# Two entry norms of the first half's tokens made within the experts' last slots, and the recurrent stage begun with its time norm

**Trace summary.** One profiled execution on the slowest core, in us unless ns is written; L12 is line 12 of the kernel. 1 busy time (PEld: TensorE's weight loads), 2 busy tenths in 40 slices (PEclk: granted clock), 3 DMA queues, 4 the chain that ended last, 5 costly groups with the idle time before them and its releaser, 6 DMA issues. The chain is left out here.

```text
span 574.9 us, 8232 instructions; the slowest of 8 cores (563.7 to 574.9 us)
## 1 busy us (share of the span) xinstructions
PE 504.7 (88%) x2660; PEld 340.8 (59%) x2660; DVE 421.2 (73%) x787; ACT 320.0 (56%) x570; POOL 274.4 (48%) x322
## 2 busy tenths in 40 slices
PE   7869999999999889799999998788878878787987
PEld 5625534343444457588888685576555556564976
DVE  2766799967416359778898776879798797888735
ACT  4302345664387677356566455677576666664444
POOL 5001232432157455558999965527438446364010
PEclk9957999997599999899999999999999999899999
DMA  5245350202022384163556312200010003000000
GB/s 121 87 144 108 92 117 16 62 3 76 5 57 84 71 183 131 33 165 124 165 161 169 111 55 59 61 1 14 6 43 14 6 12 84 2 0 1 1 1 10
DMA packets 27926, 38.17 MB, mean 66 GB/s; under 512 B 6466, under 2 KB 17840, under 8 KB 27440
## 3 DMA queue, kind: packets, MB, share of 16 engines
q1 hardware_dynamic: 27052, 36.46, 23.9%
q10 hardware_dynamic: 832, 1.18, 0.8%
HBM read 33.85 MB, written 2.49 MB: 63 GB/s over the span
## 5 line engine op out<-in xcount | busy, mean ns | idle before, releaser
L932 ACT ACTIVATE pt<-psum 128x1024 f32<-128x1024 f32 (+3 forms) x96 | 76.1, 810 | 85.2 <-PE psum L797 84.7
L1043 DVE TENSOR_REDUCE part_max<-psum 128x1 f32<-128x512 f32 (+3 forms) x152 | 90.6, 655 | 25.3 <-PE psum L774 20.3
L127 PEld LDWEIGHTS psum<-ident,centre 128*128 128x128 f32 x450 | 60.7, 205 | 18.3 <-issue 15.9
L771 PE MATMUL psum<-ka,qa 72*128 72x512 bf16 (+3 forms) x192 | 62.2, 376 | 7.9 <-DMA ka<-rows_k 6.8
L127 PE MATMUL psum<-ident,centre 128*128 128x128 f32 x450 | 65.4, 294 | 4.0 <-DVE identb L292 4.0
L991 ACT ACTIVATE va_g<-psum 128x512 f32<-128x512 f32 x66 | 39.4, 599 | 48.9 <-PE psum L871 47.2
L722 POOL TENSOR_SCALAR_AFFINE_SELECT pt<-pt 128x256 f32<-128x256 f32 x64 | 26.3, 414 | 75.3 <-ACT pt L932 74.9
L1441 POOL TENSOR_TENSOR kf<-relu 128x256 f32<-128x256 f32 x52 | 41.9, 828 | 38.2 <-ACT relu L1735 37.7
L797 PE MATMUL psum<-qa,ka 75*128 75x512 bf16 (+3 forms) x192 | 50.0, 344 | 2.0 <-DMA qa<-neg_t 2.0
L869 PE MATMUL psum<-h_hi,moe_hi 128*128 128x512 f32 x116 | 47.5, 409 | 4.6 <-ACT va_g L991 3.4
L771 PEld LDWEIGHTS psum<-ka,qa 72*128 72x128 bf16 x192 | 19.7, 105 | 47.4 <-DVE part_max L1043 32.9
(11 more groups left out here) (311 smaller groups left out, 1187.2 us busy)
## 6 DMA issues: line engine op xcount, KB each, us to landing
qa<-comb_rows SPq DMA_DIRECT2D x64, 256.0 KB, 3.7
moe_raw<-in_moe_w SPq DMA_DIRECT2D x33, 192.0 KB, 2.5
wt_c<-in_channel_w SPq DMA_DIRECT2D x4, 576.0 KB, 3.9
qa<-rows_q SPq DMA_DIRECT2D x9, 192.0 KB
ka<-rows_k SPq DMA_DIRECT2D x9, 192.0 KB
part_od<-acc SPq DMA_DIRECT2D x14, 64.0 KB, 2.1
wmod<-in_L_wmod ACTq DMA_DIRECT2D x2, 384.0 KB, 7.0
rows_q<-part_od SPq DMA_DIRECT2D x2, 384.0 KB, 3.2
```

The lines of the kernel that those rows point to most:

```text
L127: pe.matmul(bank[:, 0:P], G.centre[:, :], G.ident[:, :], start=True, stop=True)
L771: mm = pe.matmul(bank[:, nk * h:nk * (h + 1)], qa[0:ROWS, g, h0 + h, chunk(i, P)], ka[0:ROWS, g, h0 + h, k0:k0 + nk], start=True, stop=Tru ...
L932: act.activation(pt[:, u % 4, :, 0:n], score_bank[u % 2][:, :, 0:n], ACT.Exp, scale=SCALE)\
L1043: dve.tensor_reduce(part_max[:, h0:h0 + heads, slot], bank_of("fill", f)[:, 0:heads * nk].rearrange("p (h n) -> p h n", h=heads), AX_X, AL ...
```

**Starting point.**

| what | value |
|---|---|
| median of 3 runs (lowest to highest) | 573.3 us (572.78 to 575.19) |
| the profiled execution's own time | 576.67 us |
| span of its slowest core | 574.9 us |
| spans of the other seven cores | 563.7 to 569.0 us |
| busy: PE, VectorE, ScalarE, GpSimd | 88%, 73%, 56%, 48% |
| PE busy from 340 to 350 us, in the experts' last slots | 10.00 of 10 us |
| VectorE, ScalarE busy there | 7.76, 4.96 us |
| PE busy from 360 to 365 us, in the entry norms | 3.56 of 5 us |
| granted TensorE clock from 300 to 390 us | 1.00 |
| residual add of 512 tokens after the experts (L1209) | 0.74 us |
| square, logarithm, exponential of 256 tokens on ScalarE | 0.38, 0.46, 0.42 us |
| scaling, bias of 256 tokens on VectorE | 0.48, 0.35 us |

**Task.**

```python
def _layernorm(x, axis=-1, eps=1e-05):            # over the 128 channels
    m = jnp.mean(x, axis=axis, keepdims=True)
    v = jnp.var(x, axis=axis, keepdims=True)
    return (x - m) / jnp.sqrt(v + eps)

x = x + gb * _L0_ffn_ref(...)                     # 64 routed experts and a shared one
# second layer; sa, ca: shift and scale made from its conditioning vector
h = _layernorm(x, axis=-1) * (1 + ca) + sa        # entry norm 1
# inside _L1_attn_ref(h, ...):
x = layernorm(x, ln0_w, ln0_b)                    # entry norm 2
for l in range(4):
    h = layernorm(x, ln1_w[l], ln1_b[l])          # time norm
    hh = time_shift(h)
    xk = h * tmk[l] + hh * (1 - tmk[l])           # xv, xr alike
    k = einsum(xk, Wk[l]); v = einsum(xv, Wv[l]); sr = sigmoid(einsum(xr, Wr[l]))
    x = x + einsum(sr * wkv(time_decay[l], time_first[l], k, v), Wo[l])
    ...                                           # channel mixing, with a norm of its own
```

**Change tried.** The first half's residual add (`finish(0)`) moves to behind slot ENTRY = NS-7. Entry norms 1 and 2 of those 512 tokens are made in one piece of 512 each, spread over the six slots from there and the end of the block; `h` and `r` become one buffer. The recurrent stage starts with the time norm. The second half's entry norm 1 is made beside that. The key, value and receptance weights of the first layer are loaded at the end of the experts' transfers.

```diff
+        ENTRY = NS - 7
 # SyncE, at the end of the experts' transfers
+                sp.dma_start(G.raw_kv[:, :, :], A["time_w"][0, :, 0:2, :]).then_inc(G.a_in, 16)
+                sp.dma_start(G.wr_first[:, :], A["time_w"][0, :, 2, :]).then_inc(G.a_in, 16)
 # TensorE, experts
+                def entry_centre(k):
+                    if k == 0:
+                        pe.wait_ge(comb_kept, 2)
+                        pe.wait_ge(G.x_l0, 1)
+                    else:
+                        pe.wait_ge(G.h_in, 1)
+                    pe.matmul(entry_bank[:, :], G.centre[:, :], (G.x, G.h)[k][:, chunk(0)], start=True, stop=True)\
+                        .then_inc(ln.centred, 1)
+                def entry_variance(k):
+                    pe.wait_ge(ln.squared, n_in + k + 1)
+                    pe.matmul(entry_var[:, :], G.mean[:, :], G.sq[:, k, :], start=True, stop=True).then_inc(ln.variance, 1)
                     gate(n)
                     if n >= LAG:
                         down(n - LAG)
+                    if n == ENTRY + 1:
+                        entry_centre(0)
+                    if n == ENTRY + 2:
+                        entry_variance(0)
+                    if n == ENTRY + 4:
+                        entry_centre(1)
+                    if n == ENTRY + 5:
+                        entry_variance(1)
                     up(n)
 # ScalarE, experts
+                def entry_rstds(k):
+                    load_act_set(nc, act, EXP_LN_SET)
+                    act.wait_ge(ln.variance, n_in + k + 1)
+                    act.wait_ge(ln.scaled, n0 + NC)
+                    act.activation(G.rs[:, k, :], entry_var[:, :], ACT.Ln, bias=G.eps[:, 0:1]).then_inc(ln.logged, 1)
+                    ln_exp(act, G, n_in + k, k)
-                for n in range(NS - CL, NS):
-                    cut_hid(n)
-                load_act_set(nc, act, EXP_LN_SET)
+                    if n == ENTRY + 1:
+                        entry_square(0)
+                    if n == ENTRY + 2:
+                        entry_rstds(0)
+                    if n == ENTRY + 4:
+                        entry_square(1)
+                cut_hid(NS - 2)
+                entry_rstds(1)
+                cut_hid(NS - 1)
 # VectorE, experts
                 for n in range(NS):
+                    if n == ENTRY + 3:
+                        enter(0)
                     mix(n)
                     beside_slot(n)
+                    if n == ENTRY:
+                        finish(0)
                 for n in REST_BY_DVE:
                     if n >= NS - RL:
                         hid_rest(dve, n)
-                finish(0)
+                enter(1)
                 finish(1)
 # TensorE, recurrent stage
-                for q in range(2):
-                    ln_centre(pe, G, n_in + q, G.x[:, chunk(q, CQ)], q, CQ)
-                for q in range(2):
-                    ln_variance(pe, G, n_in + q, q, CQ)
-                mod_centre(0)
-                mod_centre(1)
-                in_centre(0)
-                in_centre(1)
-                mod_var(0)
-                ln_variance(pe, G, ln_in(0), 0, CQ)
-                ln_variance(pe, G, ln_in(1), 1, CQ)
-                mod_var(1)
+                pe.wait_ge(G.r_done, 1)
+                for q in range(2):
+                    time_centre(0, q)
+                mod_centre(0)
+                time_variance(0, 0)
+                mod_centre(1)
+                time_variance(0, 1)
                 for q in range(2):
-                    pe.wait_ge(G.r_done, q + 1)
-                    time_centre(0, q)
-                for q in range(2):
-                    time_variance(0, q)
-                pe.wait_ge(G.h_in, 3)
-                keys(0, 0)
-                pe.wait_ge(G.h_in, 4)
-                keys(0, 1)
+                    mod_var(q)
+                for q in range(2):
+                    pe.wait_ge(mod_logged, q + 1)
+                    keys(0, q)
                 in_centre(2)
                 in_centre(3)
 # ScalarE, recurrent stage
                 square(ln_time(0, 0), 0)
                 square(ln_time(0, 1), 1)
                 log(ln_time(0, 0), 0)
                 rstd(ln_time(0, 0), 0)
+                mod_square(0)
                 log(ln_time(0, 1), 1)
                 rstd(ln_time(0, 1), 1)
+                mod_square(1)
+                mod_rstds(0)
+                mod_rstds(1)
 # VectorE, recurrent stage
-                for q in range(2):
-                    enter(dve, G, n_in + q, q)
                 for j in range(SHARE):
                     link(take_own(x_own, G.x, j))
-                for q in range(2):
-                    enter_ln0(dve, G, ln_in(q), q, G.r_done)
-                enter_mod(0)
-                enter_mod(1)
                 time_scale(0, 0)
                 time_bias(0, 0)
                 time_scale(0, 1)
                 time_bias(0, 1)
+                enter_mod(0)
+                enter_mod(1)
                 peak(0, 0)
```

More of the change, by code:

```diff
@@ L537, in stage_core @@
         n0 = G.ln_count
-        G.ln_count += NC
+        n_in = n0 + NC
+        G.ln_count += NC + 2
         logit_psum, exp_done = mem.sem("logit_psum"), mem.sem("gate_exp")
@@ L556, in stage_core @@
         comb_bank = [G.bank[7], G.bank[6]]
+        entry_bank, entry_var = G.bank[6], G.bank[7]
         y_bank, gate_bank, up_bank = G.bank[0:2], G.bank[2:4], G.bank[4:6]
@@ L1013, in beside_slot, with entry_square @@
                             what(1)
+                def entry_square(k):
+                    act.wait_ge(ln.centred, n_in + k + 1)
+                    act.activation(G.sq[:, k, :], entry_bank[:, :], ACT.Square).then_inc(ln.squared, 1)
+                def entry_rstds(k):
[4 more added lines that the diff above has]
+                    ln_exp(act, G, n_in + k, k)
                 for u in range(NU):
@@ L1202, in _ @@
                     what(0)
-                for n in range(NS):
-                    mix(n)
-                    beside_slot(n)
                 def finish(c):
@@ L1210, in finish, with enter @@
                                              ALU.mult, ALU.add).then_inc(G.x_l0, 1)
+                def enter(k):
+                    into = (G.h[:, chunk(0)], G.r[:, 1:CH + 1])[k]
+                    weight, bias = ((G.mod[:, 1, 1:2], G.mod[:, 1, 0:1]), (G.vec[:, 44:45], G.vec[:, 45:46]))[k]
+                    dve.wait_ge(ln.rstd, n_in + k + 1)
+                    dve.scalar_tensor_tensor(into, entry_bank[:, :], weight, G.rs[:, k, :], ALU.mult, ALU.mult).then_inc(ln.scaled, 1)
+                    dve.wait_ge(ln.scaled, n_in + k + 1)
+                    dve.tensor_scalar(into, into, bias, None, ALU.add).then_inc((G.h_in, G.r_done)[k], 1)
+                for n in range(NS):
+                    if n == ENTRY + 3:
+                        enter(0)
+                    mix(n)
+                    beside_slot(n)
+                    if n == ENTRY:
+                        finish(0)
                 for n in REST_BY_DVE:
@@ L1257, in stage_rwkv @@
         m = Memory(nc, ctx)
-        raw_kv, a_in, c_in, wo_in = m.sb("raw_kv", [P, 2, P]), mem.sem("rw_a_in"), mem.sem("rw_c_in"), mem.sem("rw_o_in")
+        raw_kv, a_in, c_in, wo_in = G.raw_kv, G.a_in, mem.sem("rw_c_in"), mem.sem("rw_o_in")
         wt_a, wt_c = ([m.sb(f"wt_{what}{k}", [P, n, P]) for k in range(2)] for what, n in (("a", 6), ("c", 9)))
@@ L1295, in stage_rwkv @@
         mod_rs = [n2[:, chunk(q, CQ)] for q in range(2)]
-        n_in = G.ln_count
-        n0 = n_in + 4
+        n0 = G.ln_count
         banks = G.psum3
@@ L1359, in ln_in @@
         def ln_in(c):
-            return n0 + c if c >= 2 else n_in + 2 + c
+            return n0 + c
         ln_mid = ln_channel(OWN_UNIT, 0)
@@ L1382, in load_channel_weights @@
                     sp.dma_start(wt_c[l % 2][:, :, :], A["channel_w"][l]).then_inc(c_in, 16)
-                load_time_weights(0)
                 load_out_weights(0)
@@ L1503, in receptance @@
                         pe.wait_ge(G.ln.scaled, last + 1)
-                    pe.matmul(bank[q if u else 4 + q], wt_a[u // 2 % 2][:, WR, :], mix_t[:, q, :], start=True, stop=True)\
+                    pe.matmul(bank[q if u else 4 + q], (wt_a[u // 2 % 2][:, WR, :] if u >= 2 else G.wr_first[:, :]), mix_t[:, q, :], start=True, stop=True)\
                         .then_inc(r_psum, 1)
@@ L1649, in mod_centre @@
                 def mod_centre(q):
-                    pe.matmul(bank[4 + q], G.centre[:, :], G.x[:, chunk(2 + q, CQ)], start=True, stop=True)\
+                    pe.matmul(bank[6 + q], G.centre[:, :], G.x[:, chunk(2 + q, CQ)], start=True, stop=True)\
                         .then_inc(mod_centred, 1)
@@ L1654, in mod_var @@
                     pe.wait_ge(mod_squared, q + 1)
-                    pe.matmul(bank[6 + q], G.mean[:, :], mod_sq[q], start=True, stop=True).then_inc(mod_variance, 1)
```

(56 more changed lines are left out.)

**Estimate beforehand.** The prediction took TensorE to bound the experts' last slots and a chain of three norms the recurrent stage's start. Costs of 5.7 us less 6.7 us gained made -1.0 us: 572.3 us, range 569.8 to 575.3.

**After the run.** Change in run time: +0.59%.

| what | before | after |
|---|---|---|
| median, 20 executions each, in turn on one chip | 572.56 us (569.48 to 577.56) | 577.93 us (571.27 to 583.3) |
| ratio after to before, 95% interval | | 1.0059 (1.003 to 1.0088) |
| spans of the eight cores, profiled execution | 563.7 to 574.9 us | 566.1 to 572.3 us |
| busy: PE, VectorE, ScalarE, GpSimd | 88%, 73%, 56%, 48% | 89%, 73%, 56%, 48% |
| from slot ENTRY's weighing to the recurrent stage's start, every core | 18.3 us | 24.1 us |

The ratio leaves out executions in which one half of the chip was disturbed, the medians do not; so the ratio is the number to go by. The change made the kernel slower by 0.59%, some 3.4 us, where 1.0 us less was forecast.

What follows compares the result with a forecast made beforehand.

Steps and rivals of the forecast that it cites:

- the sum: Experts' last slots and recurrent stage's start: costs of 5.7 us less a gain of 6.7 us, -1.0 us in all.
- Costs are 5.7 us: Experts' last slots, bound by TensorE: new products, a wait for the residual add and a later last down product, 5.7 us.
- four products of 512 columns in the slots: Experts' last slots: each new product occupies TensorE for an estimated 0.85 us, 3.4 us for four.
- a first wait for the residual add: Behind slot ENTRY's weighing: TensorE comes at 336.99 us, x is there at about 338.2, 1.2 us idle.
- a later last down product: Experts' end: table load, logarithm and exponential ahead of ScalarE's last rounding copy make that product 1.1 us later.
- The scan should start 7.6 us after the first product, 6.7 us sooner: Recurrent stage's start: only the time norm stays ahead of the keys; ScalarE sets the time; 6.7 us gained of 14.3.
- The weights' earlier load shortens nothing that binds: First layer's weights: mixing them ended long before the keys, so their earlier load gains nothing.
- The strongest other side: Experts' slots: table loads and VectorE's 3 us delay SiLU and products until TensorE waits, another 2.5 us, giving 574.8 us.
- The range: Whole kernel: 569.8 to 575.3 us around 572.3; chances 0.24 faster by over 0.5%, 0.67 within, 0.09 slower.

**Why the prediction was wrong.**

The kernel became 0.59% slower (ratio 1.0059, interval 1.003 to 1.0088; 1.007 when measured again), where 572.3 us, about 1 us less, was forecast with 0.09 for slower by over 0.5%. The step that failed is that the sum was made from the stretch that the change touches, and took all else as unchanged. Within that stretch the terms held at full clock only.

**The main cause is where the buffers lie.** The change merges two activation buffers into one of 1,025 columns and allocates the first layer's weights ahead of the experts. That pushes the attention's buffers `qa`, `ka` and `part_od` from multiples of 256 bytes to 32 bytes past one, and moves the experts' buffers by 32 bytes against the multiples of 256 too. The kernel before with these 32 bytes of offset and nothing else took 577.59 us against 572.66, ratio 1.0077 (1.0047 to 1.0107). The changed kernel with the offset taken back by an unused buffer took 573.85, ratio 1.0023 (0.9989 to 1.0058). With TensorE's waits filled by products of no use in addition, it stood at 1.006 (1.0018 to 1.0102) at the odd offset and at 1.001 (0.9973 to 1.0047) with the offset taken back. The two pairs each put the offset at 0.4% to 0.5% within the changed kernel, 2.3 to 2.9 us of the 4.4 between forecast and measurement. Each pair alone could still be chance by its intervals, and each was taken on two chips; the 0.77% on the kernel before could not be chance, but there the recurrent stage's buffers moved by 32 bytes too, which the change leaves in place. Which of the buffers matter was not tried one by one.

**How the offset costs time is shown in part.** The packets of 1,024 bytes carry the queries and keys out of `part_od` and into `qa` and `ka`. By the traces' records of the first 60 us (25,600 such packets on the eight cores) one took 51.4 to 52.3 ns on average in the five traces of kernels at multiples of 256, and 54.7 to 55.7 in the six at the offset; the slowest tenth took over 51 to 59 ns in the former and over 80 to 85 in the latter. The median is 46 ns in all, and the larger packets took no longer on average. With 3,200 such packets a core on 16 engines, 3 ns more each come to 0.6 us (an estimate from these numbers). The first attention product, which waits for such a transfer, starts 0.55 us later on average in the changed kernels at the offset (33.3 against 32.8 us). In the shifted kernel before it starts only about 0.2 us later. The Trainium skill, "DMA: Bandwidth & Descriptors", section "How a descriptor splits into AXI transactions", says that a descriptor that doesn't begin at a multiple of 256 bytes has its first transaction begin at the boundary below, and that the surplus bytes, fetched and not used, cost beats. That fits the longer packets, but it speaks of bytes that are read, so it can bear on the way out of `part_od`; no run here tells the two ways apart.

What this does on the way to the end is open for the most part. Over the executions that the ratios count, the mean span of all cores is 569.0 us in the shifted kernel before and 567.9 in the change, where the kernel before has 567.0 and 566.3 on the same chips; with the offset taken back it is 567.4, and 566.9 with the waits filled besides, where the kernel before has 567.0. So the offset costs the average core 1 to 2 us. It also makes late cores more frequent, and the metric is the slowest of eight: a core above 574 us is there in 8 of 11 executions of the shifted kernel before and in 12 of 24 of the change, against 13 of 89 of the kernel before. One such event is a stretch at half clock near 137 us. It stands on 2 of 24 cores in three traces with the old placement, on 5 of 32 in four of changed kernels at the offset, on one of 8 in the shifted kernel before and on none of 16 with the offset taken back, too few to prove it. Such a core enters the experts 9 to 10 us late, or 4 to 5 where the stretch is short (6.8 us).

**The rest of the difference** is half clock and one open piece. TensorE's half clock behind the new waits, at the seam where the experts end and the recurrent stage begins, took the gain of the touched stretch: at full clock it is 1.3 us, on average of the cores, counted to the second long scan, it was nothing. And behind the second long scan the changed kernels took 180.6 us on average of 48 cores, with 12.3 us at half clock, where two traces of the kernel before and one of it with less filling show 179.4, with 7.9. The two with the offset taken back show it as well (181.2), so this does not come from the offset; it may be why even they were not faster than before, and its cause is open. Another 0.4 to 0.7 us lies outside every core's span: the measured time exceeds the slowest core's span by 1.7 us on average in the kernel before and in the changed kernels with the waits filled, and by 2.1 and 2.5 in the two series of the change; why is open too.

Step by step:

- *"Costs are 5.7 us"*: four products of 512 columns in the slots, a first wait for the residual add, a later last down product. Right: 5.8 us from slot ENTRY to the stage's start on every core. The first wait was 1.07 us (1.2 forecast), and putting the last copy ahead of the logarithm took 1.0 us off (1.1 forecast).
- *"The scan should start 7.6 us after the first product, 6.7 us sooner"*: right only at full clock. One core of eight had it, with 7.4 us to the first maximum scan. On the seven others TensorE ran at 1.2 GHz for 3.4 or 6.8 us right there, behind waits of 1.53 and 1.27 us with 1.0 us of products between them, and needed 8.6 to 10.0 us. The forecast took the durations of a chain at full clock and did not ask what the new waits do to the clock. This gives back 0.9 to 2.2 us, which is most of the net gain of 1.3 us, or more than all of it; the core that was spared got its stretch in the next unit.
- *That half clock alone is not the loss.* With both waits filled by idle products, the stretches were gone on all cores and the stage's start was 7.1 us shorter than before, but the kernel still took 578.16 us, ratio 1.006.
- *"The weights' earlier load shortens nothing that binds"*: no run shows it otherwise. But the sum has no term for anything outside the touched stretch; this is the step that failed. The buffers that come with the load and with the merged `h` and `r` shifted those of the attention and the experts, and nothing in the timeline of the seam could show it. The shift alone cost the kernel before 0.77%, and some 0.4% to 0.5% is gone from the changed kernel once it is taken back.
- *The strongest other side*, slots pushed back by table loads and VectorE's work, 2.5 us: did not happen; TensorE's idle time in the six touched slots was 1.07 to 1.08 us on every core, the wait for the residual add and nothing else, and ahead of them the cores took 133.8 us in the median in both kernels.
- *The range* of 569.8 to 575.3 us was drawn around the sum's few terms; the slowest of eight cores alone ranges over 8 us from one execution to the next (569.5 to 577.6 us before).

Half clock came at the seam on 13 of 16 cores of the changed kernel, and on none of 24 with the waits there filled. The Trainium skill, "TensorE: Matmul & The Clock Gate", section "Part 1: The HAM clock gate", says that half clock is the default and activity releases it. By that rule, new waits in front of a chain can cost clock, and the traces agree.

**What to carry to other kernels.**

Look at a diff's allocations as at its instructions: a buffer with one more column moves those behind it, here together with the weights to 32 bytes past a multiple of 256, and such a shift cost the kernel before 0.77% by itself. When a change's outcome is of the size of half a per cent, pad the buffers back to the old offsets first, or shift the old kernel, so that the change and its placement are measured apart. And where work on the critical chain is moved, add up the idle time it puts in front of TensorE: what is saved behind two waits of 1.3 to 1.5 us can run at half clock.

**What the runs showed of the hardware that was not expected.**

- 32 bytes of offset of the buffers, with the same instructions, cost 0.77% (ratio 1.0077; medians 577.59 against 572.66 us).
- Packets of 1,024 bytes out of and into buffers at that offset took 54.7 to 55.7 ns on average, in six traces, and 51.4 to 52.3 at multiples of 256, in five.
- Two waits of 1.53 and 1.27 us with 1.0 us of products between them drew a half-clock stretch of 3.4 or 6.8 us on 13 of 16 cores of the changed kernel, where the experts end and the recurrent stage begins. Filling both with products of 128 columns removed it, in three kernels on 24 of 24 cores, and with these two alone filled a wait of 1.91 us, 13 us later, drew one on 6 of 8; the three cores that had been spared at the seam had one there as well. With that one filled too, none came. In the kernel before a wait of 0.9 to 1.4 us at that place drew none on 16 cores, and one of 2.25 us drew one on 3 of 8. The length of one wait does not decide it: waits of 1.1 to 1.3 and of 1.94 us, 4.6 us apart, at the start of that kernel's recurrent stage drew one on 4 of 24.
- A half-clock stretch of 3.4 us on a chain that several engines share cost 0.9 us at the start of the recurrent stage in the changed kernel, 1.2 there in the kernel before, and 1.7 us in the unit behind.
